# Experts' sums of a window-attention and mixture kernel: another layout over the partition halves, other exchanges, stores and gate writes

## What was changed

The experts' sum of chunk 0 is laid out as the residual is (image a on partitions 64a), in bank 0. That of chunk 1, in bank 1, has the two images swapped. Only chunk 1 of the residual is copied between the halves, by two DMAs, into a third part of the residual's own buffer. The store is three DMAs, one of them over 128 partitions. The gate rows are written by two DMAs instead of one.

```diff
-        tt = [sb(f"tt{b}", [P, LT]) for b in range(4)]
-        tx = sb("tx", [P, 2, 2, CH])
+        tt3 = [sb(f"tt{b}", [P, 3, CH]) for b in range(4)]
+        tt = [t[:, 0:2, :].rearrange("p x t -> p (x t)") for t in tt3]
...
-                sp.dma_start(gates_dram[s.buf(4)].rearrange("m (x t) -> x m t", x=2), gt_rs[s.buf(2)][96:P, :]
-                             ).then_inc(gates_written, 16)
+                for x in range(2):
+                    sp.dma_start(gates_dram[s.buf(4)][:, x * CH:(x + 1) * CH], gt_rs[s.buf(2)][96 + 16 * x:112 + 16 * x, :]
+                                 ).then_inc(gates_written, 16)
...
                 for a in range(2):
-                    for x in range(2):
-                        sp.dma_start(tx[64 * x:64 * x + 64, s.buf(2), a, :],
-                                     tt[s.buf(4)][64 * a:64 * a + 64, x * CH:(x + 1) * CH]).then_inc(tx_loaded[s.buf(2)], 16)
+                    sp.dma_start(tt3[s.buf(4)][C - C * a:2 * C - C * a, 2, :], tt3[s.buf(4)][C * a:C * a + C, 1, :]
+                                 ).then_inc(tx_loaded[s.buf(4)], 16)
...
-                for x in range(2):
-                    for a in range(2):
-                        sp.dma_start(dst[x][a], ob[s.buf(2)][64 * x:64 * x + 64, a * CH:(a + 1) * CH]
-                                     ).then_inc(stored[s.buf(2)], 16)
+                sp.dma_start(out_rows[pair, 0][:, at].rearrange("c s t -> c (s t)"), ob[s.buf(2)][:, 0:CH]
+                             ).then_inc(stored[s.buf(2)], 16)
+                for a in range(2):
+                    sp.dma_start(out_parts[pair, 1, a][:, at].rearrange("c s t -> c (s t)"),
+                                 ob[s.buf(2)][C - C * a:2 * C - C * a, CH:LT]).then_inc(stored[s.buf(2)], 16)
...
-                for a in range(2):
-                    last = mm(bank[:, Y_BANK + a, :], eb[0:96, a, :], gt[s.buf(2)][0:96, :], start=False, stop=False,
+                for x in range(2):
+                    last = mm(bank[:, Y_BANK + x, :], eb[0:96, x, :], gt[s.buf(2)][0:96, :], start=False, stop=False,
                               skip_group_check=True)
...
                 for x in range(2):
                     for a in range(2):
-                        last = mm(bank[64 * x:64 * x + 64, Y_BANK + a, :], wex[64 * a:64 * a + 64, e, :],
+                        last = mm(bank[64 * (a ^ x):64 * (a ^ x) + 64, Y_BANK + x, :], wex[64 * a:64 * a + 64, e, :],
                                   gz[64 * a:64 * a + 64, s.pair(e)[1], e % 2, x * CH:(x + 1) * CH],
                                   start=(e == 0), stop=False, skip_group_check=True)
...
-                tt_(ob[s.buf(2)][:, :], two_banks(Y_BANK), tx[:, s.buf(2), :, :].rearrange("p a t -> p (a t)"),
-                    op=ALU.add).then_inc(y_ready, 1)
+                tt_(ob[s.buf(2)][:, :].rearrange("p (x t) -> p x t", x=2), bank[:, Y_BANK:Y_BANK + 2, :],
+                    tt3[s.buf(4)][:, 0:3:2, :], op=ALU.add).then_inc(y_ready, 1)
```

More of the change, by code:

```diff
@@ L48, in build_program @@
     x_rows = x.rearrange("b c h w -> (b c) (h w)")
+    out_rows = out.rearrange("(q a) c (s x r) w -> q x (a c) s (r w)", a=2, x=2, r=WS // 2)
     out_parts = out.rearrange("(q a) c (s x r) w -> q x a c s (r w)", a=2, x=2, r=WS // 2)
@@ L196, in build_program @@
         x_loaded = [sem(f"x_loaded{b}") for b in range(4)]
-        tx_loaded = [sem(f"tx_loaded{b}") for b in range(2)]
+        tx_loaded = [sem(f"tx_loaded{b}") for b in range(4)]
         stored = [sem(f"stored{b}") for b in range(2)]
@@ L316, in load_expert_bias @@
                     a, x = row // E % 2, row // (2 * E) % 2
-                    sp.dma_start(ebraw[row:row + E, a, C * x:C * x + C], expert_bias[E * a:E * a + E, C * a:C * a + C]
+                    sp.dma_start(ebraw[row:row + E, x, C * (a ^ x):C * (a ^ x) + C], expert_bias[E * a:E * a + E, C * a:C * a + C]
                                  ).then_inc(eb_loaded, 16)
@@ L329, in write_gates @@
                 sp.wait_ge(gsb_ready, s.count(2, 1))
-                sp.dma_start(gates_dram[s.buf(4)].rearrange("m (x t) -> x m t", x=2), gt_rs[s.buf(2)][96:P, :]
-                             ).then_inc(gates_written, 16)
+                for x in range(2):
+                    sp.dma_start(gates_dram[s.buf(4)][:, x * CH:(x + 1) * CH], gt_rs[s.buf(2)][96 + 16 * x:112 + 16 * x, :]
+                                 ).then_inc(gates_written, 16)
             def spread_gates(s, q):
                 if q == 0 or s.c == STRIPS - 1:
-                    sp.wait_ge(gates_written, s.count(16, 16))
+                    sp.wait_ge(gates_written, s.count(32, 32))
                 wait(sp, e_done, 2 * (s.count(4, q) - GZ_RING + 1))
@@ L355, in swap_tokens @@
                 for a in range(2):
-                    for x in range(2):
-                        sp.dma_start(tx[64 * x:64 * x + 64, s.buf(2), a, :],
-                                     tt[s.buf(4)][64 * a:64 * a + 64, x * CH:(x + 1) * CH]).then_inc(tx_loaded[s.buf(2)], 16)
+                    sp.dma_start(tt3[s.buf(4)][C - C * a:2 * C - C * a, 2, :], tt3[s.buf(4)][C * a:C * a + C, 1, :]
+                                 ).then_inc(tx_loaded[s.buf(4)], 16)
             def store(s):
                 at = slice(s.rounds(PAIRS, 1), s.rounds(PAIRS, 1) + 1)
-                dst = [[out_parts[s.buf(PAIRS), x, a][:, at].rearrange("c s t -> c (s t)") for a in range(2)]
-                       for x in range(2)]
+                pair = s.buf(PAIRS)
                 sp.wait_ge(y_ready, s.count(1, 1))
-                for x in range(2):
-                    for a in range(2):
-                        sp.dma_start(dst[x][a], ob[s.buf(2)][64 * x:64 * x + 64, a * CH:(a + 1) * CH]
-                                     ).then_inc(stored[s.buf(2)], 16)
+                sp.dma_start(out_rows[pair, 0][:, at].rearrange("c s t -> c (s t)"), ob[s.buf(2)][:, 0:CH]
[3 more added lines that the diff above has]
+                                 ob[s.buf(2)][C - C * a:2 * C - C * a, CH:LT]).then_inc(stored[s.buf(2)], 16)
             load_constants()
@@ L461, in _ @@
             for b in range(2):
-                sp.wait_ge(stored[b], 64 * (STRIPS // 2))
+                sp.wait_ge(stored[b], 48 * (STRIPS // 2))
         @block.tensor
@@ L1299, in move_scaled_gates @@
                 act.wait_ge(gt_full, s.count(1, 1))
-                wait(act, gates_written, s.count(16, 16, lag=2))
+                wait(act, gates_written, s.count(32, 32, lag=2))
                 af(gt_rs[s.buf(2)][96:P, :], bank[96:P, PRE, :], ACT.Copy).then_inc(gsb_ready, 1)
@@ L1916, in finish @@
                 dve.wait_ge(eb_done, s.count(1, 1))
-                dve.wait_ge(tx_loaded[s.buf(2)], s.rounds(2, 64) + 64)
-                wait(dve, stored[s.buf(2)], s.rounds(2, 64))
-                tt_(ob[s.buf(2)][:, :], two_banks(Y_BANK), tx[:, s.buf(2), :, :].rearrange("p a t -> p (a t)"),
-                    op=ALU.add).then_inc(y_ready, 1)
+                dve.wait_ge(tx_loaded[s.buf(4)], s.rounds(4, 32) + 32)
+                wait(dve, stored[s.buf(2)], s.rounds(2, 48))
+                tt_(ob[s.buf(2)][:, :].rearrange("p (x t) -> p x t", x=2), bank[:, Y_BANK:Y_BANK + 2, :],
+                    tt3[s.buf(4)][:, 0:3:2, :], op=ALU.add).then_inc(y_ready, 1)
             def top_step(s, n, ins):
```

## The program it belongs to

```python
x = x + conv_ref(_ln_c(x), w_qkv, bias_table, w_proj, b_proj, rel_index)
t = _to_tokens(x)
t = t + ffn_ref(_ln_t(t), router_w, router_b, expert_w, expert_b)

def ffn_ref(x, router_w, router_b, expert_w, expert_b):
    router_probs = softmax(x @ router_w + router_b, axis=-1)
    top_p, top_i = top_k(router_probs, 2)
    top_p = top_p / sum(top_p, axis=-1, keepdims=True)
    expert_out = einsum('bnd,edc->bnec', x, expert_w) + expert_b
    gathered = take_along_axis(expert_out, top_i[..., None], axis=2)
    return einsum('bnk,bnkc->bnc', top_p, gathered)
```

## Where the time went without the edit

| quantity | before |
|---|---|
| median of 3 runs | 1087.43 us |
| lowest and highest | 1084.10 and 1087.47 us |
| the profiled execution's own time | 1087.85 us |
| its span | 1086.1 us |
| granted TensorE clock, mean | 0.992 |
| busy share of TensorE, VectorE, ScalarE, GpSimd | 93%, 76%, 73%, 40% |
| moved by DMA | 189.60 MB |

### One profiled run, no edit

How to read it: one execution, slowest core, us unless ns; L and a number is a source line. 1 busy time by engine, 2 the same in 40 slices (tenths; PEclk the granted TensorE clock), 3 DMA queues, 4 the chain that set the end, 5 groups by cost and what they waited for, 6 DMA issues and landing times.

```text
span 1086.1 us, 39091 instructions
## 1 busy us (share of the span) xinstructions
PE 1014.9 (93%) x16762; PEld 576.0 (53%) x16762; DVE 827.3 (76%) x1355; ACT 797.9 (73%) x1280; POOL 432.7 (40%) x509
## 2 busy tenths in 40 slices
PE   4898899999999999999999999999999999989867
PEld 3455555555555555556555555555555555555312
DVE  4456987877787787777787887777878877787775
ACT  1498888878787877878878888877888877667510
POOL 1002434334443443444434434444344346434550
PEclk9999999999999999999999999999999999999988
DMA  6003678987777898777787987777788876876885
GB/s 200 1 22 72 158 177 190 216 194 175 184 180 169 190 214 190 183 193 181 188 190 184 215 214 180 179 176 185 186 190 215 214 185 160 194 155 145 207 194 138
DMA packets 48872, 189.60 MB, mean 175 GB/s; under 512 B 10494, under 2 KB 10750, under 8 KB 32572
## 3 DMA queue, kind: packets, MB, share of 16 engines
q1 hardware_dynamic: 48700, 187.10, 72.5%
HBM read 151.15 MB, written 18.87 MB: 157 GB/s over the span
## 4 chain that ended last, share of the span: by engine, by line
PE 82%; DVE 6%; ACT 4%; issue 4%; POOL 1%; DMA 1%; SPq 0%; DVEq 0%; ACTq 0%; POOLq 0%
PE bank L711 19%; PE bank L590 12%; PE bank L607 11%; PE bank L624 7%; PE bank L564 5%; PE bank L534 5%; PE bank L631 5%; PE bank L574 4%; PE bank L643 3%; PE bank L652 2%; PE bank L662 2%; PE bank L511 2%; DVE gz L1870 2%; PE bank L525 1%; ACT lg L1279 1%
## 5 line engine op out<-in xcount | busy, mean ns | idle before, releaser
L711 PE MATMUL bank<-gz,wex 64*64 64x512 f32 x2048 | 254.0, 606 | 6.4 <-DVE ob L1919 4.8
L1848 DVE TENSOR_REDUCE mx<-bank 128x16 f32<-128x1024 f32 x128 | 156.1, 1220 | 112.2 <-PE bank L590 111.9
L1657 POOL TENSOR_TENSOR gz<-gz,tt 128x1024 f32<-128x1024 f32 x94 | 226.7, 2426 | 29.7 <-DMA gz<-gates_dram 29.7
L1870 DVE TENSOR_TENSOR gz<-gz,tt 128x1024 f32<-128x1024 f32 x156 | 202.2, 1314 | 1.1 <-DMA gz<-gates_dram 1.1
L1855 DVE TENSOR_TENSOR probs<-bank,mx 128x1024 f32<-128x1024 f32 x128 | 156.6, 1223 | 43.9 <-PE bank L607 40.8
L1618 POOL TENSOR_TENSOR tt<-prj,xs 128x512 f32<-128x512 f32 x64 | 82.7, 1316 | 250.8 <-ACT prj L1268 250.8
L607 PE MATMUL bank<-cst,probs 128*128 128x128 f32 x1024 | 166.6, 285 | 3.9 <-issue 2.1
L1251 ACT ACTIVATE pt<-bank 128x512 f32<-128x512 f32 x256 | 151.0, 590 | 24.7 <-PE bank L607 22.7
L607 PEld LDWEIGHTS bank<-cst,probs 128*128 128x128 f32 x1024 | 108.0, 140 | 100.1 <-issue 63.1
L590 PE MATMUL bank<-km,qs 32*64 32x128 f32 x4096 | 144.2, 276 | 4.1 <-issue 2.6
L590 PEld LDWEIGHTS bank<-km,qs 32*64 32x64 f32 x4096 | 112.4, 133 | 63.1 <-issue 62.4
(11 more groups left out here) (123 smaller groups left out, 1394.9 us busy)
## 6 DMA issues: line engine op xcount, KB each, us to landing
gz<-gates_dram SPq DMA_DIRECT2D x250, 512.0 KB, 7.9
xs<-in_x SPq DMA_DIRECT2D x32, 512.0 KB, 10.1
tx<-tt SPq DMA_DIRECT2D x128, 128.0 KB, 6.4
out<-ob SPq DMA_DIRECT2D x128, 128.0 KB, 6.0
gz<-in_rel SPq DMA_DIRECT2D x1, 2048.0 KB, 8.0
gates_dram<-gt_rs SPq DMA_DIRECT2D x32, 64.0 KB
cst<-in_consts SPq DMA_DIRECT2D x1, 359.0 KB, 2.9
tt<-in_weights SPq DMA_DIRECT2D x4, 64.0 KB, 3.8
```

The source lines that it names most:

```text
L711: last = mm(bank[64 * x:64 * x + 64, Y_BANK + a, :], wex[64 * a:64 * a + 64, e, :], gz[64 * a:64 * a + 64, s.pair(e)[1], e % 2, x * CH:(x ...
L1657: tt_(gz[:, k, e % 2, :], gz[:, k, e % 2, :], tt[s.buf(4)][:, :], op=ALU.mult).then_inc(z_pool, 1)
L1848: red(mx[g % 2][:, :], two_banks(S_BANK).rearrange("p (c k) -> p c k", k=N), axis=AX_X, op=ALU.max).then_inc(max_done, 1)
L1870: tt_(gz[:, k, e % 2, :], gz[:, k, e % 2, :], tt[s.buf(4)][:, :], op=ALU.mult).then_inc(z_dve, 1)
```

## Forecast, written ahead of the run

The prediction took TensorE's own instruction stream to bound the kernel where the change acts. Its terms summed as 1087.4 - 0.5 - 0.6, about 1086 us, 8 times in 10 between 1081 and 1091.

## Timing with the edit

Run time stayed within half a per cent, down by 0.46%.

| quantity | before | after |
|---|---|---|
| median of 20 runs each | 1089.56 us | 1084.64 us |
| lowest to highest | 1084.10 to 1098.95 us | 1075.41 to 1090.97 us |
| ratio of the times, 95% interval | | 0.9954 [0.9933, 0.9975] |
| the profiled execution's own time, its span | 1087.85, 1086.1 us | 1089.38, 1087.6 us |
| granted TensorE clock of that execution, mean | 0.992 | 0.988 |

The change makes the kernel about 5 us faster. The runs of one kernel scatter over 15 us.

What follows compares the result with a forecast made beforehand.

Steps and rivals of the forecast that it cites:

- The frame: Steady part, 500 to 1000 us: TensorE's own instruction stream bounds the kernel, busy 488.5 of 500 us; exchange, stores and gate rows pass beside it.
- The quadrants' order: Experts' matmuls: same four quadrants, widths and count, only order and banks altered; each further expert still 0.85 us, so 0.
- strongest way to a slower kernel: Experts' matmuls: diagonal order lets fewer quadrants overlap, 0.43 us more per expert, 109 us over 256, 1197 us; slower had 0.14.
- The exchange and the gate writes: Per strip, two of four exchanges removed, one gate write added; little waiting on the final sum; 0 to -1 us.
- The gate writes by themselves: Second gate write may delay the spread by one issue, about 0.6 us, but TensorE does not wait for GpSimd's gz waits.
- The end: After the last sum: one store issue fewer saves at most 0.6 us, less the doubled first store's cost; -0.3 to -0.6 us.
- The sum: Whole kernel: 1087.4 - 0.5 - 0.6, about 1086 us.
- the likeliest case: Whole kernel: time within 0.3% of before, chance 0.62; faster by over 0.3% had 0.24, slower 0.14.

## Afterwards

### Why the time fell, and which step of the prediction missed

**The main cause.** The halved exchange makes the gain: two copies of 128 KB per strip instead of four, 8.4 of 189.6 MB. With the old layout, four stores and one gate write, and only the copies halved (so that its last sum adds the same copied half to both images), the kernel had a ratio of 0.9918 [0.9885, 0.9951] to the kernel before; at an equal granted clock 6.7 us of its 8.7 us remain. The change as a whole measured 0.9954 [0.9933, 0.9975], about 5 us. The road from bytes to time, as far as the traces show it, is a transfer that no source line issues. TensorE's instructions come in 133 blocks of 16 KB, which the profile counts among the packets of the 16 DMA engines that move the data. When a block lands late, TensorE stands still: of 49 pauses of over 0.5 us between 140 and 940 us in the eight traces, 47 end 1.2 to 1.9 us after a block had landed, and the other two 1.19 and 1.20 us after. That alone could be chance where a block lands every 8 us; but numbered among TensorE's 34,141 records, all 49 pauses end at a whole multiple of 256 plus 193 or 194, so each lies at the same place of a block. From 120 to 1000 us, the traces have:

| kernel | DMA share | TensorE idle | of it in pauses behind a late block |
|---|---|---|---|
| changed, with six more full copies per strip | 0.85 | 32.8 us | 23.3 us (21) |
| before | 0.79 | 21.9 us | 12.0 us (12) |
| changed, with two more full copies | 0.79 | 18.5 us | 8.8 us (8) |
| changed | 0.75 | 19.9 us | 9.7 us (9) |
| changed, with six more copies of 16 bytes per partition | 0.76 | 18.2 us | 7.0 us (10) |
| changed, with four stores and one gate write | 0.76 | 17.6 us | 5.9 us (7) |
| before, with two copies in place of four | 0.76 | 16.8 us | 4.9 us (8) |
| changed, without any exchange | 0.71 | 17.1 us | 4.3 us (6) |

What is not in such pauses stays at 9.5 to 12.8 us in all eight. The last column counts pauses over 0.3 us that end 1.2 to 1.9 us after a block; counted by their place in the block instead, the kernel before has 11.9 us, that with the six small copies 8.5 us, that of before with two copies 5.1 us, and the others as they stand. That bytes and not issues count was tried directly: six more full copies per strip took 1110.7 us, the same six issues with 16 bytes per partition 1082.1 us.

**The frame held.** The prediction said that TensorE's own instruction stream bounds the steady part. It does: 19.9 of 880 us idle after the change.

**The quadrants' order: held.** The prediction took the new order of the four array quadrants to cost nothing. The experts' matmuls took 606 ns each and 254.0 us before, 606 ns and 253.4 us after. Its strongest way to a slower kernel, less overlap of the quadrants and 1197 us (its terms add up to 1196), did not come.

**The exchange and the gate writes: missed.** The prediction counted "0 to -1 us" for them, because "TensorE waited on the final sum for only 4.8 us" and VectorE on no exchange. Both rows are right, and they were the wrong rows to ask. A copy that nobody waited for still made TensorE wait for its instruction blocks: 23.3 us behind late blocks with six more full copies per strip, 7.0 us with the same six at 16 bytes per partition. The waits marked "issue", of the kernel before alone, would have told it: 5.7 us at the values, 2.1 at the transposes, 1.5 in the middle of an expert, which the page also shows in the idle columns of its groups. The term should have been about -4 us: the 5 us measured less the 0.9 us that the shorter end shows in the traces. The gate writes by themselves were counted rightly: with the stores and the gate writes put back the kernel kept its whole gain, 0.9942 [0.9916, 0.9967].

**The end: right in kind, somewhat larger.** One store issue less was to give 0.3 to 0.6 us. From the start of the last sum to the end of the span it took 5.9 us before and 5.0 us after, 0.9 us. The other traces agree: from TensorE's last matmul to the end of the span it is 5.9 to 6.0 us in the three kernels with four stores and 5.0 to 5.1 us in the five with three. In whole runs 0.9 us is too little to be seen.

**The sum.** About 1086 us was forecast, a gain of 1.1 us on 1087.4 us; it measured 1084.64 us against 1089.56 us. The number lies in the range from 1081 to 1091 us, but the likeliest case, within 0.3%, is not what was measured: the ratio is 0.46% below one, though its interval, up to 0.9975, just reaches that case. The size of the gain was missed by a factor of over four, 1.1 us against 4.9 us. Part of the closeness of 1086 is luck, as the three runs of before that it started from lay 2 us under the median of twenty.

**What stays open.** The profiled pair itself shows only 2.3 of the 5 us in pauses, and no gain in its span. Its end ran for 17.1 us at the lower clock of 1.2 GHz, where three experts took 5.05 instead of 2.73 us. With one profile for each kernel and a scatter of 15 us between runs, the pauses can't be added up to the mean gain. That the exchange's bytes make the gain is shown by the runs' times; that they do it through late blocks rests on the place of the pauses and on their order over the eight kernels, one profile each. Two more full copies took the kernel back to 0.9988 [0.9957, 1.002] but had fewer pauses in its one profile than the changed kernel. And without any exchange the kernel was no faster than the changed one, 0.9953 [0.9925, 0.998], while six more copies cost 26 us: from a DMA share of 0.79 to 0.85 the time rose by 22 us, and from 0.75 to 0.71 it did not fall. The late blocks took no longer to move than others (1.0 to 1.4 us before the change, the median of all being 1.2 us), so they wait ahead of their first byte; which DMA engine holds them up, and with what, no record here shows. The Trainium skill, page "DMA: Bandwidth & Descriptors", section "Queues, rings and completion order", says that each DMA engine goes round its queues and drains a whole packet of one before it turns to the next. That would let data packets hold up an instruction block; no run here shows it.

### What to carry to other kernels

When the engine that bounds a kernel has waits that no engine, semaphore or data transfer explains, look at the instruction transfers in the DMA records and see whether the waits end a fixed time after one of them. Count the engine's records too: pauses that lie whole blocks apart are the engine's own fetches. If so, other DMA traffic can cost time also where nobody waits for it, as it did here between shares of 0.75 and 0.85 but not below, while six small issues more per strip cost nothing. Test it by load: add copies that nobody reads, once at full width and once at 16 bytes per partition.

### What the runs showed of the hardware

- From 140 to 940 us the eight traces together have 49 pauses of TensorE of over 0.5 us, and 47 of them end 1.2 to 1.9 us after a packet of 16 KB had landed, two 1.19 and 1.20 us after; such packets come about every 8 us. A packet itself took 0.9 to 1.9 us.
- All 49 end at a record of TensorE's (matmuls, weight loads and sequencer, 34,141 in each trace) whose number is a multiple of 256 plus 193 or 194. Most blocks cost nothing: from 120 to 1000 us about one in ten of 115 did in the kernel before.
- Pauses in the steady part can cost twice. Within or just after pauses of 2.19, 2.82 and 2.88 us the granted clock fell to its lower level for 3.4 to 6.8 us, and 32 score matmuls took 1.96 instead of 1.10 us. After two others, of 2.09 and 2.19 us, in the kernel before, it stayed at 2.4 GHz.
- Doubling the exchange's load over that of before, from 0.79 to 0.85 of the DMA engines' time, cost 22 us, while taking it away altogether, down to 0.71, gave no more than halving it, with a ratio of 0.9953 against 0.9954.
- Six more DMA issues per strip, 192 in all, cost the kernel no measurable time: 1082.1 us.
